# A four-layer token network on one core: where the causal mask of its memory attention is added

**Trace summary.** One profiled execution on the slowest core, in us unless ns is written; L12 is line 12 of the kernel. 1 busy time (PEld: TensorE's weight loads), 2 busy tenths in 40 slices (PEclk: granted clock), 3 DMA queues, 4 the chain that ended last, 5 costly groups with the idle time before them and its releaser, 6 DMA issues. The chain is left out here.

```text
span 4678.4 us, 62466 instructions
## 1 busy us (share of the span) xinstructions
PE 4458.7 (95%) x20999; PEld 2205.9 (47%) x20999; DVE 4245.2 (91%) x12247; ACT 4115.0 (88%) x2831; POOL 290.6 (6%) x313
## 2 busy tenths in 40 slices
PE   8499999999999999999999999999999999978798
PEld 7344444444444444444444444444444444447454
DVE  7699999999999999999999999999999999857577
ACT  4299999999999999999999999999999999976111
POOL 0000000000000000000000000000000000000011
PEclk8599999999999999999999999999999999988899
DMA  8366666677766676667766766666766766620564
GB/s 217 85 160 161 156 164 166 158 167 167 171 160 155 159 172 157 154 159 185 165 155 160 172 160 156 156 163 168 167 162 157 176 155 159 153 55 1 202 235 174
DMA packets 230069, 739.69 MB, mean 158 GB/s; under 512 B 25537, under 2 KB 59666, under 8 KB 220402
## 3 DMA queue, kind: packets, MB, share of 16 engines
q1 hardware_dynamic: 205170, 649.17, 52.7%
q0 software_dynamic: 24320, 86.00, 11.2%
q10 hardware_dynamic: 256, 0.52, 0.1%
HBM read 698.89 MB, written 70.26 MB: 164 GB/s over the span
## 5 line engine op out<-in xcount | busy, mean ns | idle before, releaser
L939 PE MATMUL acc<-weight,table 128*128 128x512 f32 x7680 | 3389.2, 595 | 23.5 <-ACT weight L1024 23.4
L1068 DVE TENSOR_TENSOR weight<-tile_a,tile_b 128x2048 f32<-128x2048 f32 x960 | 2212.1, 2305 | 122.2 <-DMA tile_b<-sT_all 54.1
L939 PEld LDWEIGHTS acc<-weight,table 128*128 128x128 f32 x7680 | 1433.2, 190 | 1726.5 <-issue 1643.0
L1017 ACT ACTIVATE weight<-weight 128x2048 f32<-128x2048 f32 x960 | 1824.0, 1900 | 54.7 <-DVE weight L1068 52.4
L1024 ACT ACTIVATE weight<-weight 128x2048 f32<-128x2048 f32 x960 | 1820.8, 1897 | 0.0
L939 PE MATMUL acc<-moved,table 128*128 128x512 f32 x512 | 230.2, 592 | 0.0
L1870 DVE SCALAR_TENSOR_TENSOR gated<-ps_h,nb,gateB 128x1024 f32<-128x1024 f32 x128 | 158.5, 1279 | 76.4 <-PE ps_h L1722 66.1
L1081 DVE MATCH_REPLACE8 rest<-listed,sims 128x64 f32<-128x64 f32 x1024 | 207.9, 217 | 0.0
L1085 DVE MATCH_REPLACE8 rest<-listed,rest 128x64 f32<-128x64 f32 x1024 | 203.0, 212 | 0.0
L810 POOL DMA_DIRECT2D moved<-sT_all x128 | 107.6, 983 | 1045.1 <-DMA moved<-sT_all 1043.5
L1079 DVE MAX8 listed<-sims 128x8 f32<-128x64 f32 x1024 | 159.1, 219 | 9.2 <-PE sims L851 6.8
(11 more groups left out here) (229 smaller groups left out, 3419.1 us busy)
## 6 DMA issues: line engine op xcount, KB each, us to landing
tile_a<-sT_all SPq DMA_DIRECT2D x512, 512.0 KB, 8.0
tile_b<-sT_all SPq DMA_DIRECT2D x256, 512.0 KB, 8.2
moved<-sT_all SPq DMA_DIRECT2D x128, 512.0 KB, 7.5
moved<-sT_all POOLq DMA_DIRECT2D x128, 512.0 KB
gateB<-gates_dram SPq DMA_DIRECT2D x64, 1024.0 KB, 5.9
sT_all<-sT SPq DMA_DIRECT2D x64, 512.0 KB, 5.7
rdenB<-rows_all SPq DMA_DIRECT2D x64, 512.0 KB, 12.9
table_sorted<-in_table SPq DMA_DIRECT2D x16, 1024.0 KB, 11.9
```

What stands on the lines that cost most here:

```text
L939: last = mm(acc[u % 2][:, cc], table[:, jp, i, low, :], buffer(u, d)[:, low, cc], start=c == 0, stop=c == CHUNKS - 1)
L1017: a.activation(buffer(u, d)[:], buffer(u, d)[:], ACT.Prelu, alpha=STEEP).then_inc(q["bent"], 1)
L1068: v_.tensor_tensor(weight[n % RING][:], spread(tile_a[i % A_RING][:], 1, 2), tile_b[:, 2 * jp:2 * jp + 2], ALU.add).then_inc(q["sum_dve"], 1)
```

**Timings so far.**

- median of 3 runs: 4693.88 us (4688.69 to 4700.74)
- the profiled execution: 4680.19 us, span 4678.4 us
- busy: TensorE, VectorE, ScalarE, GpSimd: 95%, 91%, 88%, 6% of the span
- mask matmul (L888), first and last start: 303.4 and 4162.1 us, 64 of them
- busy in 2100 to 2600 us: TensorE, VectorE, ScalarE: 496.07, 479.48, 495.05 us
- granted TensorE clock in that stretch: 1.00

**Reference program.**

```python
sim = jnp.einsum('bihd,bjhd->bhij', q, k)
neg = -jnp.finfo(sim.dtype).max
causal = jnp.tril(jnp.ones((n, n), dtype=bool))
sim = jnp.where(causal, sim, neg)
attn = jax.nn.softmax(sim, axis=-1)
out = jnp.einsum('bhij,bjhd->bhid', attn, v)
```

**Patch.** The mask is no longer put into PSUM by a matmul with the identity, and the logits are no longer accumulated on it. VectorE adds it as it reads the logits, into `probs` in SBUF, and the maximum and the subtraction read `probs` in place of PSUM. The copy of the identity made for the matmul goes.

```diff
--- before.py
+++ after.py
@@ -560,8 +560,7 @@
 
         score_w = sb("score_w", [P, 2, HEADS, 2 * NK], F32R)
         wq_all = sb("wq_all", [P, 2, HEADS * D], F32R)
-        causal = sb("causal", [P, SEQ], F32R)
-        ident_r = sb("ident_r", [P, P], F32R)
+        causal = sb("causal", [P, SEQ])
 
         acc = [core.ps(f"acc{i}", [P, BLK], scope) for i in range(2)]
         side = core.ps("side", [P, BLK], scope)
@@ -623,7 +622,6 @@
                     split(nc, s, score_w[:].rearrange("p a h k -> p a (h k)"), side[:])
                     dve.wait_ge(q["keys_in"], 16 * 5)
                     split(nc, s, wq_all, wq_in[:])
-                    s.did(nc.vector.tensor_copy(ident_r[:], ident[:]))
                     dve.wait_ge(q["masks_made"], 1)
                     for i in range(2):
                         hp = slice(i * SEQ, (i + 1) * SEQ)
@@ -885,13 +883,11 @@
                     pe.wait_ge(q["acc_scaled"], w + 1)
                     if w == 0:
                         pe.wait_ge(q["wo_in"], 16)
-                    mm(side[:, 0:HALF].rearrange("p (t k) -> p t k", t=TILES), ident_r[:],
-                       spread(causal[:], 1, TILES), start=True, stop=False)
                     for t in range(TILES):
                         at = [slice((2 * t + i) * SEQ, (2 * t + i + 1) * SEQ) for i in range(2)]
                         for i in range(2):
                             last = mm(side[half(i), t * SEQ:(t + 1) * SEQ],
-                                      qT[:, w % 2, at[i]], accS[0:D, at[i]], start=False, stop=t == TILES - 1)
+                                      qT[:, w % 2, at[i]], accS[0:D, at[i]], start=True, stop=True)
                         if t == TILES - 1:
                             last.then_inc(q["logits_ps"], 1)
                         for i in range(2):
@@ -1143,11 +1139,13 @@
                 def softmax_in(w):
                     dve.wait_ge(q["logits_ps"], w + 1)
                     logits = side[:, 0:HALF].rearrange("p (t k) -> p t k", t=TILES)
-                    s.did(v_.reduce_max(top1[:], logits, axis=AX))
-                    s.settle()
                     if w > 0:
                         dve.wait_ge(q["probsT_ps"], w)
-                    v_.tensor_tensor(probs[:], logits, spread(top1[:], 2, SEQ), ALU.subtract
+                    s.did(v_.tensor_tensor(probs[:], logits, spread(causal[:], 1, TILES), ALU.add))
+                    s.settle()
+                    s.did(v_.reduce_max(top1[:], probs[:], axis=AX))
+                    s.settle()
+                    v_.tensor_tensor(probs[:], probs[:], spread(top1[:], 2, SEQ), ALU.subtract
                                      ).then_inc(q["logits_ready"], 1)
 
                 def copy_probsT(w):
```

**After the run.** The edit hardly moved the run time (+0.30%).

| kernel | median | against before |
|---|---|---|
| before | 4693.66 us (10 runs) | |
| changed | 4708.52 us (10 runs) | +14.9 us, ratio 1.0030 (1.0021 to 1.0038) |
| changed, timed again on another occasion | 4704.7 us (6 runs), before beside it 4685.02 | +19.7 us, ratio 1.0043 (1.0031 to 1.0055) |

The changed kernel is slower by 0.3 to 0.4%. A ratio with its interval is not exactly the quotient of the two medians beside it.

A forecast was written before the change was run, and what follows sets the result against it. It took VectorE and the transfers its own progress releases to set the pace. The added pass, 64 * 0.70 = 45 us, was to come through a bit over half, 24 us, giving 4718 us, range 4695 to 4742 us.

The forecast's parts named there:

- its removed matmul is worth little: TensorE, memory stage: one 128x512 matmul less per unit, 0.79 us from start to end, worth little as TensorE follows ScalarE.
- the pass costs 0.70 us of VectorE: VectorE between d = 9 and d = 10: one more 128x512 pass, 0.70 us a unit, 45 us if passed on in full.
- the load of tile_b ties the end of a unit to the start of the next: Sum d = 15 releases tile_b's second half for the next unit's d = 2; the other 47 us are VectorE's own work.
- the share that is absorbed: Part of the pass's 45 us is hidden by waits; a bit over half, 24 us, comes through.
- The forecast that the kernel would be over 0.3% slower: Whole kernel: chance 0.64 of slower by over 0.3%, against 0.29 for within 0.3% and 0.07 for faster.
- The first reason: Transfer queues: tile_b's load stands behind three tile_a loads started after ScalarE's row copy, so issuing it later costs less.
- The second reason: Memory stage: in some units ScalarE alone sets the pace, so part of VectorE's added pass is absorbed; no separate size.
- The strongest way to the other side: Queues absorb the whole delay, TensorE's freed 0.25 us a unit comes through: 4678 us; faster by over 0.3% had chance 0.07.

**Why the prediction was right, and which size was off.**

The main cause. In the memory stage VectorE waits for loads that its own last sums of a unit release: its sum d = 15 releases the second half of the score tile tile_b, which its sum d = 2 of the next unit needs. The mask pass, 681 ns of 128x512, was put between d = 2 and d = 15 and lengthened that stretch from 49.86 to 50.5 us, as the mean of 48 of the 64 units; there VectorE is idle for only 0.6 to 0.7 us. Two like passes in the same place made the kernel 60.2 us slower; moved to just after the sum d = 15, where VectorE waits for the loads anyway, they cost 9.7 us. That difference shows the cause. It does not show which release binds: the loads for the next unit are also released by d = 13 and d = 14, and no run put work between these sums.

Point by point:

- The prediction held that TensorE, the busiest engine (496 of 500 us), only follows, and that its removed matmul is worth little. Right, and nothing of it could be measured: with the matmul taken away and no pass added the time had a ratio of 1.0009 (0.9997 to 1.0021) to before, and with the pass in, the kernels with and without the matmul took 4707.54 and 4704.7 us, with ratios of 1.0042 and 1.0043. With the matmul gone and no pass added, TensorE waited 40 us more for ScalarE's weights instead. The Trainium skill, in Perfetto Trace Analysis, section Identifying the Most-Contended Engine, warns that a high busy share of the matmuls is not a good measure of how close TensorE is to its roofline. The traces agree in this much: the matmuls were busy in 496 of 500 us, and work taken away from it brought nothing.
- It held that the pass costs 0.70 us of VectorE and the other two passes stay as they are. They stayed (681 and 692 ns before, 686 and 692 ns after), and the stretch of the loop grew by 0.65 us on average, 42 us in all 64 units. The Trainium skill, in VectorE: DVE Perf Modes, section on the TRN2 errata, gives (N + 151) / 0.96 for an fp32 `tensor_tensor` of N elements, which is 691 ns for 512: the trace agrees with 692 ns for the subtraction.
- It held that the load of tile_b ties the end of a unit to the start of the next, and that the rest of the period is VectorE's own work. Right as far as the traces go: SyncE issued the load 0.03 us after the end of d = 15 as the median of 48 units, and d = 2 started within 0.3 us of its landing in 47 of 48 units before and in 46 after; from d = 2 to d = 15 VectorE was idle for 0.6 to 0.7 us.
- The term whose size was off is the share that is absorbed: of the 45 us of the pass a bit over half, 24 us, was to come through. Of 42 us, 14.9 and 19.7 us came through in the two timings of the changed kernel, a bit over a third to a bit under half, and 20.6 and 22.5 us with the matmul kept. The forecast that the kernel would be over 0.3% slower was borne out by the second timing (0.31 to 0.55%), while the first (0.21 to 0.38%) lies across that line.
- The reason given for the absorption fits only in part, so that its size came near is in part luck. The first reason was that the load stands behind three tile_a loads whose start follows ScalarE's row copy and not VectorE. Of these three, two do: the first was issued 6.95 us after the start of the row copy before and 6.91 us in the changed kernel. The third waits for VectorE's own sum d = 14 and moved with the pass: the median time from it to the load of tile_b was 4.03 us before and after. And the gain is there ahead of all three: the first half of tile_b, issued 7.6 us before the end of d = 15 in both, landed 2.00 us before that end in the trace of before and 2.45 us in that of the changed kernel, the second half 11.50 and 11.34 us after it. What did come earlier, as seen from d = 15, is a transfer that GpSimd issues after the row copy, with the thresholds that the tile_a loads wait for: it landed 4.82 us ahead of the end of d = 15 before and 5.64 us in the changed kernel. That the row of loads starts sooner because this transfer is out of the way sooner is an argument; no run changed the queues alone, and the cause of the absorption stays open.
- The second reason was that in some units ScalarE alone sets the pace. This can have been the case in few units at most: before, d = 2 waited for the load in 47 of 48 units, and ScalarE waited for VectorE 44 times in 55 units, after 54 times.
- What became shorter was VectorE's wait ahead of d = 0 of a unit, from 0.72 us before to 0.40 in the changed kernel; the one ahead of d = 2 stayed, 0.92 and 1.04 us. One pass got 0.37 us back, two passes 0.45. That the second gains so little agrees with the times: one pass costs 15 to 22 us, two cost 60 us, so the second alone costs 38 to 45 us, nearly its full size, an estimate from these figures.
- The strongest way to the other side, with 0.2 to 0.4 us a unit (13 to 26 us in all) from the freed TensorE, did not come: the kernel without the matmul and without the pass is at most 1.4 us faster than before by its interval.

**What to carry to other kernels.**

When the busiest engine shows waits for the next one, and that for a third, look at what the third waits for. If it is a load that its own last steps release, the loop from release to use can set the pace, however full the other engines look. Ask then where in the loop new work on that engine stands. Here two passes of 128x512 just after the last release cost 9.7 us, and between use and release 60.2 us; a single pass there still had part of its cost absorbed. Moving a step from a fuller engine to a less full one did not pay here, as the fuller one only followed.

**What the runs showed of the hardware that was not expected.**

VectorE's passes were no slower for reading PSUM, at 128x512: the subtraction took 692 ns with the logits in PSUM (before) and 692 ns with both operands in SBUF (changed), the maximum 681 ns from PSUM and 686 ns from SBUF, and the new addition, with the logits in PSUM, 681 ns. The maximum of before is not among the rows above:

```profile
L1146 DVE TENSOR_REDUCE top<-side 128x8 f32<-128x512 f32 x55 | 37.5, 681 | 0.0
```

The table in the Trainium skill's VectorE: DVE Perf Modes, section on the TRN2 errata, has 120 fixed cycles from PSUM against 58 from SBUF, which at 0.96 GHz would make a PSUM pass (120 - 58) / 0.96 = 65 ns longer, an estimate from that page; the measured durations show no such difference, and they decide.
